# Item pooling moved ahead of turning the item ids, and the attention products moved to lookup chunks 8, 11, 14 and 17

## The diff under test

TensorE runs `pool_rows` before `turn_items`, and ScalarE evicts the pooled sums before the turned items. `hidden(0)` moves from behind chunk 5 to behind chunk 8, and the distance between the four products becomes three chunks (8, 11, 14, 17; it was 5, 9, 13, 17). `gather_pooled` moves from behind chunk 2 to behind chunk 5. `turn_indices` stays behind chunk 7, now ahead of `hidden(0)`, and ScalarE's `keep_cats` moves ahead of `keep_hidden(0)`. No instruction is added or removed.

```diff
--- before.py
+++ after.py
@@ -714,21 +714,21 @@
                     pe.sem_inc(rest_put, NR)
                     pe.reg_add(heads_taken, heads_taken, NF + NR)
 
-                lookups(0, 2)
+                lookups(0, 5)
                 if not first and not second:
                     gather_pooled(g - 2)
-                lookups(2, 5)
-                hidden(0)
                 lookups(5, 7)
                 if not last_one and not final:
                     turn_indices(g + 1)
-                lookups(7, 9)
+                lookups(7, 8)
+                hidden(0)
+                lookups(8, 11)
                 hidden(1)
                 add_logits(0)
-                lookups(9, 13)
+                lookups(11, 14)
                 hidden(2)
                 add_logits(1)
-                lookups(13, 17)
+                lookups(14, 17)
                 hidden(3)
                 add_logits(2)
                 lookups(17, 20)
@@ -736,8 +736,8 @@
                 lookups(20, 28)
                 spread_weights()
                 lookups(28, NCH)
+                pool_rows()
                 turn_items()
-                pool_rows()
 
                 if last_one:
                     gather_pooled(b)
@@ -891,9 +891,9 @@
 
                 if not first and not second:
                     keep_pooled(g - 2)
-                keep_hidden(0)
                 if not last_one and not final:
                     keep_cats(g + 1)
+                keep_hidden(0)
                 keep_block(0)
                 keep_hidden(1)
                 keep_hidden(2)
@@ -902,10 +902,10 @@
                 softmax()
                 keep_block(2)
                 keep_block(3)
+                keep_sums()
                 if not last_one:
                     keep_items(tp_put, HEAD_FILLS, NF, 0, idT)
                     keep_items(rest_put, REST_FILLS, NR, NF, restT)
-                keep_sums()
                 if last_one:
                     keep_pooled(b)
                     act.wait_ge(hid_put, 2 * COLS * GROUPS)
```

## The computation

```python
def _attention_pool(seq, tgt, w1, b1, w2, b2):      # seq: samples x 200 x 96, tgt: samples x 96
    t = jnp.broadcast_to(tgt[:, None, :], seq.shape)
    cat = jnp.concatenate([seq, t, seq - t, seq * t], axis=-1)
    h = jax.nn.relu(cat @ w1 + b1)
    logits = h @ w2 + b2
    w = jax.nn.softmax(logits, axis=1)
    return jnp.sum(w * seq, axis=1)

user = emb_user[user_id]
cand = concat(emb_item_id[cand_item_id], emb_item_cat[cand_item_cat])    # 64 + 32
exp_seq = concat(emb_item_id[exp_item_id], emb_item_cat[exp_item_cat])   # 2048 x 200 x 96
ipv_seq = concat(emb_item_id[ipv_item_id], emb_item_cat[ipv_item_cat])
exp_out = _attention_pool(exp_seq, cand, att_w1, att_b1, att_w2, att_b2)
ipv_out = _attention_pool(ipv_seq, cand, att_w1, att_b1, att_w2, att_b2)
x = concat(num_feat1, num_feat2, user, cand, exp_out, ipv_out)
h = relu(bn(x @ fc1_w + fc1_b)); h = relu(bn(h @ fc2_w + fc2_b))
return sigmoid(h @ fc3_w + fc3_b - log(1 / score - 1))
```

## The kernel as it stood

| what | value |
|---|---|
| median of 3 runs | 4865.76 us |
| profiled execution | 4875.24 us, its span 4873.3 us |
| PE busy | 4570.6 us, 94% |
| DVE busy | 4026.3 us, 83% |
| POOL busy | 2621.4 us, 54% |
| ACT busy | 2199.2 us, 45% |
| chain that ended last | PE 69%, issue 10%, DVE 8%, POOL 6%, ACT 3%, DMA 2% |

### Profiler output for the unedited kernel

The page is one execution under the profiler, slowest core; times in us unless marked ns, Lnnn a source line. Parts: engine busy times, 40 slices in busy tenths (PEclk is TensorE's granted clock), DMA queues, the critical chain, the costliest instruction groups (busy, mean ns, idle before and its releaser), DMA issues.

```text
span 4873.3 us, 233033 instructions
## 1 busy us (share of the span) xinstructions
PE 4570.6 (94%) x87194; PEld 3131.6 (64%) x87194; DVE 4026.3 (83%) x11706; ACT 2199.2 (45%) x4766; POOL 2621.4 (54%) x2593
## 2 busy tenths in 40 slices
PE   4999999999999999999999999999999999999997
PEld 2666666666666666666666666666666666666664
DVE  6888888888888888888888888888888888888881
ACT  1444444444444444444444444444444444444443
POOL 6555555555455545555555555555555555555552
PEclk9999999999999999999999999999999999999998
DMA  3223333323333333342232343332333333233321
GB/s 65 60 62 76 63 62 76 62 64 75 60 61 63 75 61 63 68 70 61 76 62 62 66 71 62 64 75 61 63 75 62 71 67 63 62 77 62 62 62 9
DMA packets 151009, 314.37 MB, mean 65 GB/s; under 512 B 92935, under 2 KB 93769, under 8 KB 133833
## 3 DMA queue, kind: packets, MB, share of 16 engines
q0 software_dynamic: 81152, 82.74, 19.3%
q1 hardware_dynamic: 69067, 218.86, 12.7%
HBM read 299.75 MB, written 1.65 MB: 62 GB/s over the span
## 4 chain that ended last, share of the span: by engine, by line
PE 69%; issue 10%; DVE 8%; POOL 6%; ACT 3%; DMA 2%; POOLq 1%; DVEq 1%; SPq 0%; ACTq 0%
PE cp L584 32%; PE hb L550 11%; PE hb L545 8%; PE lp L631 7%; POOL rows L388 6%; DVE onehot L1093 4%; PE lp L679 3%; PE misc L656 3%; PE hb L526 2%; DMA rows<-in_emb_item_id,idx 2%; ACT prob L862 1%; DVE sorted_keys L982 1%; DVE keys L987 1%; PE misc L692 1%; PE hb L772 1%
## 5 line engine op out<-in xcount | busy, mean ns | idle before, releaser
L388 POOL DMA_INDIRECT rows<-in_emb_item_id,idx x2488 | 2554.2, 1027 | 2141.1 <-PE lp L679 1400.3
L1093 DVE TENSOR_SCALAR onehot<-cat_of,table_row 128x1536 bf16<-128x1536 f16 (+1 forms) x4096 | 2501.2, 648 | 174.5 <-PE cp L584 173.9
L584 PE MATMUL cp<-onehot,cat_parts 128*32 128x384 bf16 x49152 | 2346.5, 336 | 147.0 <-DVE rows L1108 66.2
L584 PEld LDWEIGHTS cp<-onehot,cat_parts 128*32 128x32 bf16 x49152 | 1451.0, 97 | 916.6 <-issue 424.7
L839 ACT ACTIVATE hid<-hb,poolT 96x400 f32<-96x400 f32 x2048 | 1042.5, 586 | 1284.6 <-PE hb L550 1284.6
L550 PE MATMUL hb<-seq_area,w_id 64*96 64x96 f32 x8192 | 632.1, 269 | 4.5 <-issue 4.3
L550 PEld LDWEIGHTS hb<-seq_area,w_id 64*96 64x96 f32 x8192 | 480.7, 159 | 203.1 <-issue 136.8
L848 ACT ACTIVATE seq_area<-cp 128x384 f32<-128x384 f32 (+1 forms) x512 | 262.3, 512 | 664.5 <-PE cp L584 659.9
L1118 DVE SCALAR_TENSOR_TENSOR w_id<-prod_id,candT,wseq_id 128x96 f32<-128x96 f32 x2048 | 515.2, 309 | 0.0
L545 PE MATMUL hb<-seq_area,w_cat 32*96 32x208 f32 (+1 forms) x8192 | 482.0, 349 | 5.4 <-ACT hid L839 4.5
L631 PE MATMUL lp<-hid,w_cols 96*32 96x400 f32 x4096 | 449.6, 510 | 1.3 <-ACT hid L839 1.3
(11 more groups left out here) (118 smaller groups left out, 2103.0 us busy)
## 6 DMA issues: line engine op xcount, KB each, us to landing
cat_of<-cat_turned SPq DMA_DIRECT2D x128, 1600.0 KB
rows<-in_emb_item_id,idx POOLq DMA_INDIRECT x2488
idx_raw<-in_seq_item_id SPq DMA_DIRECT2D x128, 25.0 KB
idx_raw<-in_seq_item_cat SPq DMA_DIRECT2D x128, 25.0 KB
cat_turned<-cat SPq DMA_DIRECT2D x128, 12.5 KB
rows<-in_emb_item_id,idx_fixed POOLq DMA_INDIRECT x16, 3.4
rows<-in_emb_item_cat,idx_fixed POOLq DMA_INDIRECT x16, 2.8
rows<-in_emb_user,idx_fixed POOLq DMA_INDIRECT x16, 5.4
```

Source lines behind the costliest of these rows:

```text
L388: return pool.indirect_dma_start(out=dst, out_offset=None, in_=table, in_offset=bass.IndirectOffsetOnAxis(ap=at, axis=0))
L584: last = nc.tensor.matmul(cp[m % 2][s, 0:w * LANES], cat_parts[:, c, k, :], onehot[m % 2][:, c, 0:w * P].rearrange("p (l x) -> p l x", x=P ...
L1093: V.tensor_scalar(onehot[m % 2][:, c, 0:w * P], cat_of[u][:, a * P:(a + w) * P], table_row[:, c:c + 1], None, ALU.is_equal).then_inc(oneho ...
```

## A guess before measuring

The prediction took TensorE, busy 94% of the span, as the bound: 4866 + 150 + 65 - 50 - 8 - 15 = about 5008 us. Allowing for a smaller hidden(0) wait and more issue gaps regained, it put 4990 us likeliest, range 4900 to 5050.

## Timing with the edit

New time over old: 1.0165, so slower.

The changed kernel takes 4949.73 us, the median of 4 runs (4947.33 to 4953.08); the kernel before beside it takes 4868.88 us. The ratio is 1.0165, 95% interval [1.0138, 1.0192]: 81 us slower. The profiled execution has a span of 4945.6 us, 72.3 us over the 4873.3 us of before.

A forecast was written before the change was run, and what follows sets the result against it.

The forecast's parts named there:

- The prediction's first step: At the group's end, TensorE reaches the pooling about 1.2 us before lane_sel is finished: 127 times, +150 us.
- hidden(1): Three chunks behind hidden(0), it waits about 0.5 us a group for hidden(0)'s four evictions: +65 us in all.
- The gathers: GpSimd's gathers start earlier and are needed later, so about 50 of TensorE's 54.2 us of waits for them go.
- The gains: Savings set against the new waits: 50 us for gathers, 8 for the pooled sums, 15 of issue gaps.
- issue gaps: TensorE's 35.2 us of issue gaps may partly hide in the new waits, saving say 15 us.
- the pooled sums: TensorE's 8.2 us of waits for the pooled sums go, counted as 8 us saved.
- the sum in the prediction: 4866 us plus 150 and 65 for new waits, less 50, 8 and 15 saved: about 5008 us.
- both new waits: TensorE's waits at the pooling for lane_sel, +150 us, and at hidden(1) for hidden(0)'s evictions, +65 us.

## Afterwards

### Why the prediction was right, and which of its terms were off

The forecast was slower, 4990 us with a range of 4900 to 5050; measured were 4949.73 us against 4868.88 us, ratio 1.0165 [1.0138, 1.0192].

**Main cause, as forecast.** The prediction's first step was that in the new order TensorE comes to the pooling before VectorE has made lane_sel, a delay which the turning of the item rows had hidden. It was so: TensorE waited 204.3 us in 126 groups, 1.6 us each, where it had waited 2.3 us in all. With select_lanes moved ahead of the last two early one-hots and nothing else changed, that wait fell to 2.3 us (with 15.3 us of short gaps) and the kernel took 4779.96 us where the kernel before took 4862.78 beside it: 83 us less, where the changed kernel took 81 us more.

**The size of that wait was set too low.** The prediction took 1.2 us per group, 150 us in all, from the end of the lookups to the end of lane_sel. In one group of the trace after, the lookups end at 2410.44, lane_sel is finished at 2411.55 and the pooling starts at 2412.07. The prediction let the pooling start with the end of lane_sel and left out the last 0.52 us: 1.6 us in place of 1.2. What fills the 0.52 us was not separated. The Trainium skill ("Perfetto Trace Analysis", Summary: the profiler window per engine type) says that the window shown for a VectorE instruction leaves out the time its semaphore takes to arrive; the gap agrees in kind.

**hidden(1), as forecast.** Three chunks behind hidden(0), with no add_logits between, do not cover four evictions. Forecast were 0.5 us a group, 65 us; measured 73.5 us more than before. With hidden(0) one chunk sooner the wait fell from 78.0 to 17.4 us and the kernel took 4873.74 us, 14 us over the kernel before beside it (4859.52) in place of 81.

**The gathers, as forecast.** 54.2 us of waits for GpSimd's gathers were there before, 50 were to go, and all went. With the new order at the group's end alone 2.4 us were left, so the order is enough for it; with the new chunk positions alone, too, they fell, to 20.5 us, which the prediction had not seen.

**The gains were set too low, and here the sum failed.** Of the idle time ahead of the lookups the prediction counted only the 35.2 us of issue gaps, and 15 of them as saved. It passed over 66.2 and 45.6 us of the same kind, because the profile named VectorE's results as their releaser, although in the group read the one-hots had been ready for microseconds. The three rows together fell from 147.0 to 40.1 us, 107 saved where 15 stood. Most of it is one stall where TensorE's loop of two groups begins again, 101.7 us before and 24.2 after; the small pauses in the groups between, 20.9 us, went too. The new order did this: with the order alone 51.7 us of the three rows were left, with the chunk positions alone 160.7, and with lane_sel early, so without any long pause, 44.5. A wait for lane_sel ahead of the turning, in the old order, left 92.0 us and the kernel took 5007.66 us. What TensorE waits for in the stall is inferred and not shown. The lookups begin about 2 us (1.94 to 2.18) behind the landing of a 16 KB packet of instructions, at 55 of the 61 turns before and at all 61 after. The last product ahead of the turn ends 0.3 us behind that landing where it is of the pooling, and 1.7 us behind it where it is of the turning (medians), so the new order leaves less of the time uncovered.

**The clock was not in the sum.** TensorE's busy time fell by 33.3 us with the same 87194 matmuls. Before, a wait of 4.34 us for the gathers was followed by the granted clock at 0.50, which is 1.2 GHz, and the pooling then took 3.54 us in place of 2.34. With those waits gone the mean granted clock rose from 0.983 to 0.994, and TensorE's busy time at 1.2 GHz fell from 144.4 to 47.4 us. With the order alone the clock was 0.992 and the busy time 4535.3 us, 35 us less than before. That the clock is all of the 33 us is not shown: with the chunk positions alone it rose to 0.988, and the busy time stayed at 4571.3 us. The savings of the change come to about 200 us: 54 of waits for the gathers, 107 of idle time ahead of the lookups, 8 for the pooled sums and 33 of busy time.

Put together: the sum in the prediction was +142 us; the costs came out at 275 in place of 215, and the savings at 202 in place of 73; the rest is 73 us, and the profiled spans differ by 72.3. The direction held because both new waits were read rightly from the old trace. That the time came out only about 40 us under the 4990 is in part luck: costs that were set 60 us too low made up for about half of the savings that were missed, 129 us.

### What to carry to other kernels

When a step moves ahead of another, look up when its operand is finished, not only whether there is work to be saved: here 1.5 us of turning had hidden a wait worth 200 us, and the changed kernel only became faster than the old one (4779.96 us against 4862.78) when VectorE made that operand sooner. The old order with the operand made sooner was not run. Space products that share output buffers by the time their eviction takes, counting all that stands between them; the one pair without an add_logits needed a fourth chunk. Where the named releaser of idle rows had long been done, look at where in the loop they stand: they may be one stall, and an order can take most of it away.

### What was not expected of the hardware

Waits of TensorE cost twice. In the kernel before, 11 of the 128 turnings ran slower than 1.7 us where the usual is 1.5, all of them right behind waits of 2.5 to 4.6 us for the gathers, and the clock stood at 0.50 in the 2 us stretch after a wait of 4.34 us. Not every such wait did it: behind four others, of 2.5 to 3.1 us, the turning took 1.5 us. In the changed kernel, where the longest wait in the loop for lane_sel is 2.3 us and stands ahead of the pooling, no turning was slow. But shorter waits are not safe in themselves: in the kernel that waits for lane_sel ahead of the turning, 11 turnings of 1.8 to 2.8 us stood right behind waits of 2.0 to 2.1 us, while behind 95 others of that length the turning took 1.5 us.

The stall at the loop's turn depends on what is issued ahead of it. With the pooling last it is mostly 1.3 to 2.2 us in the kernel before; with the turning last it is under 0.9 us in the changed kernel and at most 1.1 us in the run with the order alone and in that with lane_sel early.
